# Attention scores of a token tower: k's score terms of both sides in one DRAM row, shift-row transfers begun by ScalarE

### Which function is being tuned?

```python
xn = (x - mu) * rsqrt(var + 1e-5) * ln_g + ln_b
x_origin, x_emap, x_lbp = split(xn, 3, axis=1)       # (64, 250, 64) each
def cross(x1, x2):                                   # 8 heads of 8
    q, k, v = x1 @ Wq.T + bq, x2 @ Wk.T + bk, x2 @ Wv.T + bv
    attn = softmax(einsum('bhid,bhjd->bhij', q, k) * 64 ** -0.5)
    return einsum('bhij,bhjd->bhid', attn, v) @ Wo.T + bo
h = cross(x_origin, x_emap) + cross(x_origin, x_lbp)
h = h + attention(layernorm(h))                      # one head of 64
h = h + experts(layernorm(h))                        # top 1 of 32
```

### What was edited?

The DRAM tensor of the terms is split in one for q (`qd`) and one for k (`kd`). In `kd` a row holds both sides' 125 values one behind the other, so a store of k's part writes pieces of 500 bytes and not of 250, and the eight stores of a sequence's parts become six. `k_stack` and `z_parts` take the order that fits it, and the setup's loads of constant rows into `k_stack` become twelve where they were six. The two stores of shift rows are no longer begun by SyncE: ScalarE begins each one right behind the copy that fills `sh_rows`. Side 1's two loads of shift rows are begun by ScalarE behind its third exponential of the trip; side 0's stay on SyncE behind the stack loads.

```diff
-        zd = nc.dram_tensor("zd", (1 + SIDES, 6, 2 * D, P), BF16, kind="Internal").ap()
+        qd = nc.dram_tensor("qd", (6, 2 * D, P), BF16, kind="Internal").ap()
+        kd = nc.dram_tensor("kd", (6, 2 * D, SIDES * P), BF16, kind="Internal").ap()
...
-        z_parts = sb("z_parts", [128, 1 + SIDES, 3, P], BF16)
+        z_parts = sb("z_parts", [128, 3, 1 + SIDES, P], BF16)
...
-        k_stack = [sb(f"k_stack{i}", [128, SIDES, PAIRS, NT], BF16) for i in range(BUFS)]
+        k_stack = [sb(f"k_stack{i}", [128, PAIRS, R, SIDES, P], BF16) for i in range(BUFS)]
...
-        N_FIRST_DMAS, N_CONST_DMAS = 8, 8 + BUFS * 2
+        N_FIRST_DMAS, N_CONST_DMAS = 8, 8 + BUFS * 2 * SIDES
...
-        STACK_DMAS, SHIFT_LOADS, HIGH_DMAS, MID_DMAS, LOW_DMAS = 4, 2, 3, 3, 2
+        STACK_DMAS, SHIFT_LOADS, HIGH_DMAS, MID_DMAS, LOW_DMAS = 4, 2, 2, 2, 2
...
-            q_terms = zd[0].rearrange("t (i m g r) c -> m (t i) (g r c)", m=2, g=PAIRS, r=R)
-            k_terms = zd[1:].rearrange("s t (i m g r) c -> m (t i) s (g r c)", m=2, g=PAIRS, r=R)
-
-            def shift_store(side, batch):
-                wait(sp, shT_taken[side], batch + 1)
-                sp.dma_start(shift_parts[side], sh_rows[:, side, :]).then_inc(shift_stored[side], 16)
...
             def store_part(part, q_at, k_at, stored):
-                for i in range(1 + SIDES):
-                    to = zd[i, k_at if i else q_at].rearrange("t p c -> p t c")
-                    sp.dma_start(to, z_parts[:, i, part, :].unsqueeze(1).to_broadcast(list(to.shape))).then_inc(stored, 16)
+                for terms, at, groups in ((qd, q_at, slice(0, 1)), (kd, k_at, slice(1, 1 + SIDES))):
+                    to = terms[at].rearrange("t p c -> p t c")
+                    src = z_parts[:, part, groups].rearrange("p s c -> p (s c)")
+                    sp.dma_start(to, src.unsqueeze(1).to_broadcast(list(to.shape))).then_inc(stored, 16)
...
-                    sp.dma_start(k_stack[i][64 * par + SHIFT:64 * par + KROWS], shift_rows).then_inc(consts_loaded, 16)
+                    rows = slice(64 * par + SHIFT, 64 * par + KROWS)
+                    for side in range(SIDES):
+                        sp.dma_start(k_stack[i][rows, :, :, side, :].rearrange("p g r c -> p (g r) c"),
+                                     shift_rows[:, side].rearrange("p g (r c) -> p (g r) c", r=R)).then_inc(consts_loaded, 16)
...
             def iteration(t, k, live):
                 (n, a, b, c, d, e, f, g), on = batches(t, live)
-                if on("C"):
-                    shift_store(1, c)
                 if on("A"):
                     wait(sp, z_high, a + 1)
                     store_part(0, slice(0, 3), slice(2, 5), high_stored)
-                if on("C"):
-                    shift_load(1, c, (k - 3) % BUFS)
-                if on("A"):
                     wait(sp, z_mid, a + 1)
                     store_part(1, slice(3, 6, 2), slice(1, 6, 4), mid_stored)
                     wait(sp, z_low, a + 1)
-                    sp.dma_start(zd[0, 4], z_parts[:, 0, 2, :]).then_inc(low_stored, 16)
-                    sp.dma_start(zd[1:, 0].rearrange("s p c -> p s c"), z_parts[:, 1:, 2, :]).then_inc(low_stored, 16)
+                    sp.dma_start(qd[4], z_parts[:, 2, 0]).then_inc(low_stored, 16)
+                    sp.dma_start(kd[0], z_parts[:, 2, 1:].rearrange("p s c -> p (s c)")).then_inc(low_stored, 16)
...
-                        sp.dma_start(k_stack[ka][rows].rearrange("p s g c -> p s (g c)"), k_terms[par]).then_inc(stacks_loaded, 16)
+                        sp.dma_start(k_stack[ka][rows].rearrange("p g r s c -> p (g r s c)"), k_terms[par]).then_inc(stacks_loaded, 16)
                 if on("B"):
-                    shift_store(0, b)
                     shift_load(0, b, (k - 2) % BUFS)
...
-                                         k_stack[k][at:at + SHIFT, side, pair, :], start=True, stop=True)
+                                         k_stack[k][at:at + SHIFT, pair, :, side, :], start=True, stop=True)
...
-                                         k_stack[k][at:at + rows, side, pair, kt * P:(kt + 1) * P],
+                                         k_stack[k][at:at + rows, pair, kt, side, :],
...
                 act.copy(sh_rows[:, side, :], src[0:SHROWS, 0:P]).then_inc(shT_taken[side], 1)
+                act.wait_ge(shT_taken[side], batch + 1)
+                act.dma_start(shift_parts[side], sh_rows[:, side, :]).then_inc(shift_stored[side], 16)
+
+            def shift_load(side, batch, k):
+                wait(act, shift_stored[side], batch * 16 + 16)
+                rows = shift_parts[side].rearrange("(m a g r) c -> m a (g r c)", m=2, a=3, r=R)
+                for par in range(2):
+                    at = 64 * par + SHIFT + 3 * side
+                    act.dma_start(q_stack[k][at:at + 3].rearrange("p g c -> p (g c)"), rows[par]).then_inc(shift_loaded[side], 16)
...
-                    act.copy(z_parts[:, :, 0, :], m1[:, 0:3 * P].rearrange("p (s c) -> p s c", c=P)).then_inc(z_high, 1)
+                    act.copy(z_parts[:, 0], m1[:, 0:3 * P].rearrange("p (s c) -> p s c", c=P)).then_inc(z_high, 1)
...
                 if on("C"):
                     exp_pair(4, c)
+                    shift_load(1, c, (k - 3) % BUFS)
...
```

More of the change, by code:

```diff
@@ L273, in _ @@
             ys = out.rearrange("n (p r) d -> n p r d", r=R)
-            q_terms = zd[0].rearrange("t (i m g r) c -> m (t i) (g r c)", m=2, g=PAIRS, r=R)
-            k_terms = zd[1:].rearrange("s t (i m g r) c -> m (t i) s (g r c)", m=2, g=PAIRS, r=R)
-            def shift_store(side, batch):
-                wait(sp, shT_taken[side], batch + 1)
-                sp.dma_start(shift_parts[side], sh_rows[:, side, :]).then_inc(shift_stored[side], 16)
+            q_terms = qd.rearrange("t (i m g r) c -> m (t i) (g r c)", m=2, g=PAIRS, r=R)
+            k_terms = kd.rearrange("t (i m g r) c -> m (t i) (g r c)", m=2, g=PAIRS, r=R)
             def shift_load(side, batch, k):
@@ L898, in iteration @@
                     wait(dve, z_low, a)
-                    dve.tensor_tensor(z_rest[:], m1[:, 0:3 * P].rearrange("p (s c) -> p s c", c=P), z_parts[:, :, 0, :],
+                    dve.tensor_tensor(z_rest[:], m1[:, 0:3 * P].rearrange("p (s c) -> p s c", c=P), z_parts[:, 0],
                                       ALU.subtract).then_inc(z_rest_ready, 1)
@@ L1059, in iteration @@
                     wait(pool, mid_stored, a * (16 * MID_DMAS))
-                    pool.tensor_tensor(z_parts[:, :, 1, :], z_rest[:], one[:].unsqueeze(2).to_broadcast([128, 1 + SIDES, P]),
+                    pool.tensor_tensor(z_parts[:, 1], z_rest[:], one[:].unsqueeze(2).to_broadcast([128, 1 + SIDES, P]),
                                        ALU.mult).then_inc(z_mid, 1)
@@ L1063, in iteration @@
                     wait(pool, low_stored, a * (16 * LOW_DMAS))
-                    pool.tensor_tensor(z_parts[:, :, 2, :], z_rest[:], z_parts[:, :, 1, :], ALU.subtract).then_inc(z_low, 1)
+                    pool.tensor_tensor(z_parts[:, 2], z_rest[:], z_parts[:, 1], ALU.subtract).then_inc(z_low, 1)
                 if on("N"):
```

### What does the profiler show before the change?

How to read it: one execution, slowest core, us unless ns; L and a number is a source line. 1 busy time by engine, 2 the same in 40 slices (tenths; PEclk the granted TensorE clock), 3 DMA queues, 4 the chain that set the end, 5 groups by cost and what they waited for, 6 DMA issues and landing times.

```text
span 1383.7 us, 41656 instructions
## 1 busy us (share of the span) xinstructions
PE 1229.0 (89%) x14235; PEld 837.5 (61%) x14235; DVE 946.6 (68%) x1974; ACT 902.3 (65%) x1679; POOL 798.8 (58%) x1860
## 2 busy tenths in 40 slices
PE   3688989899999999999999989998999999989975
PEld 1245666566666666666666666666666666656654
DVE  3457767777777777777777777777767776766621
ACT  1146667676777667777767776776777667767641
POOL 2245666566656666666665666666656665656321
PEclk9799999999999999999999999999999999999985
DMA  3333344334434343434343433343434343433100
GB/s 55 70 73 74 63 75 84 63 77 71 84 63 76 72 84 65 78 69 84 68 76 67 84 65 76 70 84 66 78 67 84 66 78 67 84 65 68 33 6 6
DMA packets 222595, 94.69 MB, mean 68 GB/s; under 512 B 170932, under 2 KB 222389, under 8 KB 222554
## 3 DMA queue, kind: packets, MB, share of 16 engines
q1 hardware_dynamic: 222554, 94.16, 37.4%
HBM read 51.60 MB, written 42.50 MB: 68 GB/s over the span
## 4 chain that ended last, share of the span: by engine, by line
DMA 44%; PE 22%; SPq 16%; issue 9%; POOL 4%; DVE 3%; ACT 1%; POOLq 0%; ACTq 0%; DVEq 0%
DMA zd<-z_parts 22%; DMA shift_parts<-sh_rows 14%; DMA q_stack<-shift_parts 8%; SPq L291 6%; PE exp_bank L394 4%; SPq L343 3%; POOL z_parts L1060 3%; SPq L342 3%; PE max_bank L379 3%; PE o_bank L408 2%; PE m L457 2%; DVE z_rest L899 2%; PE m L456 2%; SPq L327 2%; PE m L430 1%
## 5 line engine op out<-in xcount | busy, mean ns | idle before, releaser
L873 DVE TENSOR_REDUCE neg_max<-max_bank 125x4 f32<-125x1000 f32 x512 | 613.9, 1199 | 281.7 <-PE max_bank L379 273.3
L682 ACT ACTIVATE probs<-exp_bank 125x1000 f32<-125x1000 f32 x512 | 514.9, 1006 | 96.1 <-PE exp_bank L394 82.8
L394 PE MATMUL exp_bank<-q_stack,k_stack 51*125 51x250 bf16 (+1 forms) x2048 | 214.8, 288 | 91.7 <-DMA q_stack<-shift_parts 89.8
L408 PE MATMUL o_bank<-probs,v_aug 125*32 125x250 f32 x4096 | 273.1, 384 | 0.0
L379 PE MATMUL max_bank<-k_stack,q_stack 48*125 48x250 bf16 x2048 | 202.3, 275 | 7.5 <-DMA k_stack<-zd 5.7
L394 PEld LDWEIGHTS exp_bank<-q_stack,k_stack 51*125 51x125 bf16 (+1 forms) x2048 | 105.3, 133 | 144.6 <-DMA q_stack<-shift_parts 87.6
L1024 POOL TENSOR_TENSOR st<-st,minus_half 125x2 f32<-125x2 f32 (+1 forms) x192 | 175.0, 912 | 15.1
L408 PEld LDWEIGHTS o_bank<-probs,v_aug 125*32 125x32 f32 x4096 | 108.1, 110 | 82.8 <-issue 34.7
L1081 POOL TENSOR_TENSOR h1b<-h,bo_sb 125x130 f32<-125x130 f32 x64 | 29.6, 462 | 179.3 <-DVE h L954 176.9
L379 PEld LDWEIGHTS max_bank<-k_stack,q_stack 48*125 48x125 bf16 x2048 | 115.8, 134 | 25.8 <-DVE neg_max L873 7.5
L693 ACT ACTIVATE hidden<-m 128x500 f32<-128x500 f32 x128 | 75.2, 588 | 80.1 <-PE m L430 80.1
(11 more groups left out here) (139 smaller groups left out, 2096.5 us busy)
## 6 DMA issues: line engine op xcount, KB each, us to landing
k_stack<-zd SPq DMA_DIRECT2D x128, 187.5 KB, 3.5
zd<-z_parts SPq DMA_DIRECT2D x192, 93.8 KB, 3.9
zd<-z_parts SPq DMA_DIRECT2D x256, 62.5 KB
x_in<-x SPq DMA_DIRECT2D x64, 187.5 KB
q_stack<-zd SPq DMA_DIRECT2D x128, 93.8 KB, 3.0
q_stack<-shift_parts SPq DMA_DIRECT2D x256, 5.9 KB
out<-y_sb SPq DMA_DIRECT2D x64, 62.5 KB
shift_parts<-sh_rows SPq DMA_DIRECT2D x128, 11.7 KB, 2.7
```

The lines of the kernel that those rows point to most:

```text
L394: last = pe.matmul(exp_bank[0:P, par, kt * NT:(kt + 1) * NT], k_stack[k][at:at + rows, side, pair, kt * P:(kt + 1) * P], q_stack[k][at:at ...
L408: last = pe.matmul(o_bank[32 * j:32 * j + 32, side * NT:(side + 1) * NT], v_aug[k][:, side * R + kt, head, :], probs[:, head, kt, :], star ...
L682: act.activation(probs[:, head:head + 2].rearrange("p h k q -> p h (k q)"), exp_bank[0:P, :, 0:R * NT], ACT.Exp, scale=SCALE).then_inc(exp ...
L873: dve.tensor_reduce(neg_max[:, side].rearrange("p r (m g) -> p m r g", g=PAIRS)[:, :, :, pair], max_bank[0:P, :, 0:R * NT].rearrange("p m ...
```

### How long did it take before?

| what | value |
|---|---|
| time, median of 3 runs | 1390.61 us (1387.98 to 1397.77) |
| profiled execution: its own time, its span | 1385.25 us, 1383.7 us |
| TensorE matmul busy | 1229.0 us (89%) |
| VectorE, ScalarE, GpSimd busy | 946.6 (68%), 902.3 (65%), 798.8 us (58%) |
| granted TensorE clock, mean | 0.968 |
| DMA packets; of these under 512 bytes | 222595; 170932 |
| chain that ended last, by engine | DMA 44%, TensorE 22%, SyncE's queue 16%, "issue" 9% |
| the two largest parts of that chain | stores of the parts to `zd` 22%, stores of the shift rows 14% |
| one trip of the loop, from a store of side 1's shift rows (700.01) to the next (720.03) | 20.02 us |

### Did it help?

New time over old: 0.9353, so faster.

The changed kernel takes 1302.62 us (median of 4 runs, 1299.67 to 1307.69) where the kernel before takes 1393.6 in the same comparison: a ratio of 0.9353, 95% interval 0.9305 to 0.9402. The forecast was 1342 us between 1305 and 1382: the direction was right, the gain nearly twice as large as forecast (91 against 49 us).

What follows compares the result with a forecast made beforehand. The prediction took SyncE's chain of waits for shift rows, 1.33 us a trip, as winnable above TensorE's own 18.5 us. From 1390.6 us, 64 trips at -0.8 (-51) and +2 for setup gave about 1342, between 1305 and 1382.

Steps and rivals of the forecast that it cites:

- its first reason: Side 0's shift store, begun by ScalarE and not behind SyncE's stack loads, lands its loads nearly 2 us earlier.
- Side 0's store begins some 0.1 us after its copy, and the wait goes.: Side 0's shift store on ScalarE: begun some 0.1 us after the copy, ending TensorE's wait, half of 1.33 us a trip.
- The 6.02 us from the issue of the last store of the terms to its landing shrink by 1 to 2 us.: SyncE's queue: the terms' stores need two thirds of the packets, so 6.02 us shrinks 1 to 2 us; stack loads come forward.
- Side 0's wait, taken as 0.67 us a trip, goes, and half of side 1's.: TensorE's waits for shift rows, 1.33 us a trip: side 0's half and half of side 1's won, about 1.0 us.
- The reason given for side 1: Side 1's loads stand behind an exponential, but on a queue no longer holding the terms' stores ahead; half its wait won.
- ScalarE's four issues cost 0.2 us a trip.: ScalarE begins four transfers a trip, perhaps 0.43 us each, ahead of exponentials; most is absorbed, 0.2 us a trip charged.
- The steady gain of 0.8 us a trip.: Net gain in each steady trip: about 1.0 us of waits won less 0.2 us for ScalarE's issues.
- Every trip counted at the steady gain.: Whole run: 64 trips, all taken at -0.8 us, give -51 us.
- The six more loads of the setup cost 1 to 2 us once.: Setup: six more loads cost 1 to 2 us once, entered in the sum as +2.
- The feared way to the slow side: ScalarE's issues delay exponentials fully, side 1's rows land later: 1.7 us a trip added, 0.7 won, about 1455 us; slower 0.07.

### Why the kernel got faster, and why the forecast was too small

**The main cause.** TensorE, nearly full otherwise, waited in every trip for shift rows (the split maxima of one side, which go through DRAM into `q_stack`). They came late because SyncE begins all transfers in program order and stood in that order waiting for the stores of the score terms (the bf16 parts of q and k) to land; side 0's store of shift rows began 2.04 us after its data were ready. In 800 us TensorE's wait was 53.2 us before and 7.1 after; a trip went from 19.74 to 18.66 us. Either half of the change can take side 0's wait away: the move of the store to ScalarE, or the new layout, whose stores land sooner. What each is worth was measured on two chips, on which not the same things were moved.

- Where the kernel before takes 1394.5 us, as in the measured comparison (1393.6), moving side 0's store alone to ScalarE gave 0.9612, that is 3.9 of the 6.5 points. This is what the forecast named as its first reason, and it is confirmed: side 0's wait of 30.4 us in 800 went to nothing. How the other 2.6 points are shared between the layout and side 1's transfers was not tried on such a chip, nor was the layout by itself. The trace after suggests that it might give as much there without the move: in seven trips from 660 to 780 us SyncE is done with beginning the stack loads at most 0.5 us after side 0's copy has ended (702.36 against 702.35, 721.32 against 720.83), so it could have begun the store almost as early as ScalarE did.
- On another chip, where stores land sooner and the kernel before takes 1327 us, the layout alone gave 0.9617, the move of both sides' stores and side 1's loads to ScalarE alone 0.9998, and both together 0.9704. There the earlier landing of the terms' stores (first stack load 7.9 us behind the store of side 1's rows, in place of 9.8) frees SyncE early enough: it begins side 0's store within 0.21 us of its copy in the trips read, and the four issues on ScalarE only cost: 1290.0 against 1278.1 us. In the 0.9998 side 0's wait went to nothing too; what that won was lost in 10 of 53 trips in which side 1's loads, begun by ScalarE in the old layout, landed late.

The Trainium skill (DMA: Bandwidth & Descriptors, "Issuing engines are not separate DMA queues") says that starting transfers from several engines saves only the time that the sequencer takes to start them, since all run on the same 16 DMA engines. The 0.9998 for both sides' stores and side 1's loads agrees in its total. The 0.9612 for side 0's store alone, 56 us, has another source than the time to start a transfer: the store had stood behind the landing of other stores, until 2.04 us after its own data were ready, and it is this wait that the move took away.

**Point by point.**

- *Side 0's store begins some 0.1 us after its copy, and the wait goes.* Right: 0.03 us in the trace after, and no wait in front of side 0's products.
- *The 6.02 us from the issue of the last store of the terms to its landing shrink by 1 to 2 us.* They became 4.03 (715.59 to 719.62 in the trace after); over four trips each the means are 5.8 and 3.7 us, about 2.1 less, the upper end. Packets fell from 222595 to 165827.
- *Side 0's wait, taken as 0.67 us a trip, goes, and half of side 1's.* Too small for both. Side 0's was 0.75 us a trip (30.4 in 40.5 trips), and all of it went. Side 1's: it fell from 22.9 us in 40.5 trips to 7.1 in 42.9, from 0.57 to 0.17 us a trip, 71%. The wait for both sides fell by 1.15 us a trip and not by 1.0. The reason given for side 1, loads on a queue without the terms' stores ahead of them, is not borne out where it was tried. On the faster chip it was the layout that won: with the layout alone side 1's wait was nil, and with all four transfers moved to ScalarE in the old layout it was 12.2 us in 800 where the kernel before has 12.8. On the chip of the comparison it was not tried.
- *ScalarE's four issues cost 0.2 us a trip.* Right in size over the whole run: TensorE waits 0.17 us a trip for ScalarE in the trace after (7.3 us in 42.9 trips), and on the faster chip the runs with and without the four issues lie 0.19 us a trip apart. In the steady trips there the price was larger, 18.48 against 18.15 us.
- *The steady gain of 0.8 us a trip.* This step of the sum failed most: it was 1.05 (66.1 us in 63 trips). Of the difference 0.15 us is the wait, 1.15 and not 1.0, and the rest small terms, such as ScalarE's cost of 0.17 and not 0.2. That is 16 of the missing us.
- *Every trip counted at the steady gain.* This step failed too. The first trips are no steady trips: the pipeline fills, and TensorE has less to do. The first output came 17.2 us earlier, where 7 trips at 0.8 less 2 us for the setup give about 4. From 20 to 160 us TensorE's wait for shift rows went from 13.6 to 1.8 us, and that for `k_stack` from 5.7 to 3.3; from 40 to 160 us TensorE was busy 111.61 us in place of 100.31, and the granted clock went from 0.89 to 0.97. That is 13 more. And there are not 64 trips but 70, 7 ahead of the first output and 63 behind it, another 5 us at 0.8. The three together are the way from the forecast 49 to the 83.5 us between the spans; the medians lie 91 us apart.
- *The six more loads of the setup cost 1 to 2 us once.* About right: they hold SyncE's queue for 2.1 us more (start, duration, before and after):

```profile
9.57 2.03 SPq L312 DMA_DIRECT2D k_stack<-shift_rows  x6
```

```profile
9.55 4.17 SPq L312 DMA_DIRECT2D k_stack<-shift_rows  x12
```

- *The feared way to the slow side*, exponentials delayed in full by ScalarE's issues, shows as a small cost only: ScalarE has 0.39 us between the copy and the next exponential, and TensorE waits 0.17 us for it.

### What carries over to other kernels?

Before moving a transfer to another engine's queue, ask what it waits for where it stands: if it is another transfer's landing, try first to make that landing sooner. On the faster chip this paid more, 0.9617 alone against 0.9704 with the move, and it costs the other engine nothing. When a sum over trips is made, price the filling of the pipeline by its own rows: here the first output came 17.2 us earlier, where seven steady trips would have given 7. Two remedies for one wait do not add up; time each alone, and on more than one chip where transfers are on the path.

### What did the runs show of the hardware?

- The same kernel took 1327 us on one chip and 1394.5 on another; in the measured comparison, whose chip is not on record, it took 1393.6. The traces of the changed kernel differ in how soon its stores land (size of the store, median us to landing), first where it took 1302.6 us, then where it took 1290.0:

```profile
kd<-z_parts SPq DMA_DIRECT2D x64, 125.0 KB, 4.1
...
kd<-z_parts SPq DMA_DIRECT2D x64, 62.5 KB, 3.7
```

```profile
kd<-z_parts SPq DMA_DIRECT2D x64, 125.0 KB, 3.1
...
kd<-z_parts SPq DMA_DIRECT2D x64, 62.5 KB, 3.2
```

- Longer packets cost the DMA engines little more each. On the faster chip the packets of the kernel before took 35.7% of 16 engines' 1327.5 us for 222554 packets, and those of the layout alone 29.6% of 1276.1 us for 165786: an estimate from these of 34 and 36 ns a packet, for the same bytes.
- A wait of TensorE of 2.25 us (it worked again at 310.98) was followed by a granted clock of 0.50 from 312 to 314 us, and the trip with both took 22.33 us where the median trip of the same kernel takes 18.5.
